# Split weights kept in device memory after group 0 of a GRU and transformer kernel

## What was changed

In group 0 the weights are split as before, and both parts of a chunk are then stored by SyncE's queue to a tensor `w_dram` in device memory; the first Q and K chunks, split by the recurrence, are stored too. In groups 1 to 3 ScalarE, VectorE and `raw` take no part in split steps: GpSimd waits until the place is free and brings both parts there by two DMAs on its own queue, 512 KB each. TensorE waits on one of six semaphores of those loads. Some split steps stand a little earlier in the list: F2 block 0 in all groups, F1 block 1 and V of the first visit in groups 1 to 3.

```diff
yield from mix(fp(0, 0) + outs,
                        [ln(4, "scale") + ln(5, "norm"), ln(4, "lturn", "shift") + ln(5, "scale"),
                         ln(4, "halve") + ln(5, "lturn", "shift"), ln(5, "halve"), ln(6, "gate"), ln(7, "gate")],
-                       [[]] + split(g, ("F2", 0), 0, 1))
+                       split(g, ("F2", 0), 0, 1))
         yield from mix(fo(0, 0) + fp(1, 0),
                        [ln(6, "norm"), ln(6, "scale"), ln(6, "lturn", "shift") + ln(7, "norm"),
                         ln(6, "halve") + ln(7, "scale"), ln(7, "lturn", "shift"), ln(7, "halve")],
-                       [[]] + split(g, ("F1", 1), 0) + [[]] + split(g, ("F1", 1), 1))
+                       split(g, ("F1", 1), 0, 1) if g else [[]] + split(g, ("F1", 1), 0) + [[]] + split(g, ("F1", 1), 1))
         yield from fp(0, 1)
         yield from mix(fo(0, 1) + fo(1, 0), split(g, ("F2", 1), 0, 1) + [[], []] + split(g, ("F1", 2), 0, 1))
         yield from fp(1, 1)
@@ -885,7 +885,7 @@
 
     def first_projections(g):
         yield from mix([("P", g, 0, j) for j in range(8)], ln_slots(g, 1, [4, 5, 6, 7]) if g else [],
-                       [[]] * 3 + split(g, ("V", 0), 0) + [[]] + split(g, ("V", 0), 1))
+                       split(g, ("V", 0), 0, 1) if g else [[]] * 3 + split(g, ("V", 0), 0) + [[]] + split(g, ("V", 0), 1))
         yield ("bv", g, 0)
 
     def all_steps():
@@ -920,7 +920,18 @@
     ln_steps = [st for st in steps if st[0] == "norm"]
     ln2_place = {st: n for n, st in enumerate(st for st in ln_steps if st[2] == 2)}
     fp_place = {st: n for n, st in enumerate(st for st in unit_steps if st[0] == "Fp")}
-    split_steps = [st for st in steps if st[0] == "split"]
+
+    split_steps = [st for st in steps if st[0] == "split" and st[1] == 0]
+    load_steps = [st for st in steps if st[0] == "split" and st[1]]
+    RING = 6
+
+    def quad(name):
+
+        return (name[0], VISITS[name[1]]) if name[0] in "QKVO" else name
+
+    kept_weights = [(st[2], st[3]) for st in split_steps if st[2][1] != len(VISITS) - 1 or st[2][0] not in "QKVO"]
+
+    kept_weights[2:2] = [(("Q", 0), 0), (("Q", 0), 1), (("K", 0), 0), (("K", 0), 1)]
 
     turned = {"PE": [st for st in steps if st[0] == "turn" and HALVES.index((st[2], st[3] // 2)) >= len(HALVES) - 2]}
     turned["DVE"] = [st for st in steps if st[0] == "turn" and st not in turned["PE"]]
@@ -990,6 +1001,8 @@
         s_unit, s_act_took, s_dve_took = sem("s_unit"), sem("s_act_took"), sem("s_dve_took")
         s_raw = [sem(f"s_raw{i}") for i in range(RAW)]
         s_w_hi, s_w_lo = sem("s_w_hi"), sem("s_w_lo")
+        s_w_kept, s_w_here = ([sem(f"s_w_{n}{i}") for i in range(RING)] for n in ("kept", "here"))
+        w_dram = nc.dram_tensor("w_dram", [len(kept_weights), 2, P, 2 * W], F32R, kind="Internal").ap()
         s_score, s_turned, s_head = sem("s_score"), sem("s_turned"), sem("s_head")
         s_max, s_less, s_exp, s_sum, s_rec, s_prob = (sem(f"s_{n}") for n in ("max", "less", "exp", "sum", "rec", "prob"))
         s_pT = {"PE": sem("s_pT_copied"), "DVE": sem("s_pT")}
@@ -1068,9 +1081,28 @@
             return (done("V", g, len(VISITS) - 1, TILES - 1), done("Fp", g, 0, 1, HQ - 1),
                     done("Fp", g, 1, 1, HQ - 1), done("Fp", g, 2, 1, HQ - 1))[i]
 
-        def chunk_ready(g, name, part):
-
-            return place[("split", g, name, part)] + 1
+        def home(name):
+
+            what, i = name
+            return {"Q": wq, "K": wk, "V": wv, "O": wo, "F1": F1_IN[i % 4], "F2": F2_IN[i % 4]}[what]
+
+        def wait_chunk(eng, g, name, part):
+
+            st = ("split", g, name, part)
+            if g == 0:
+                eng.wait_ge(s_w_lo, split_steps.index(st) + 1)
+            else:
+                m = load_steps.index(st)
+                eng.wait_ge(s_w_here[m % RING], 32 * (m // RING + 1))
+
+        def wait_kept(eng, st):
+
+            _, g, name, _ = st
+            upto = len(kept_weights) if g else kept_weights.index((name, 0)) if (name, 0) in kept_weights else \
+                len([c for c in kept_weights[:2] + kept_weights[6:] if split_steps.index(("split", 0, *c)) < split_steps.index(("split", 0, name, 0))]) + 4
+            before = [n for n, c in enumerate(kept_weights[:upto]) if home(c[0]) is home(name)]
+            for n in before[-2:]:
+                eng.wait_ge(s_w_kept[n % RING], 32 * (n // RING + 1))
 
         def ln_columns(t):
             return slice(t * P, (t + 1) * P)
@@ -1091,6 +1123,14 @@
                 src, _, k = chunk(name, part)
                 wait(sp, s_w_lo, n - RAW + 1)
                 sp.dma_start(raw[n % RAW][:].rearrange("p (k n) -> p k n", k=k), src).then_inc(s_raw[n % RAW], 16)
+
+            def keep_weights(n):
+                name, part = kept_weights[n]
+                _, dst, k = chunk(name, part)
+                wait(sp, s_w_kept[n % RING], 32 * (n // RING))
+                for i in range(2):
+                    sp.dma_start(w_dram[n, i].bitcast(F32).rearrange("p (k n) -> p k n", k=k), dst[i].bitcast(F32))\
+                        .then_inc(s_w_kept[n % RING], 16)
 
             def load_gate(dst, which, g, t, s):
                 for i in range(2):
@@ -1131,8 +1171,13 @@
             sp.dma_start(b2, ffn_b2.partition_broadcast(P)).then_inc(s_const, 16)
             for st in steps:
                 what, g = st[0], st[1]
-                if what == "split" and place[st] + RAW < len(split_steps):
-                    load_chunk(place[st] + RAW)
+                if what == "split" and g == 0:
+                    n = split_steps.index(st)
+                    if n + RAW < len(split_steps):
+                        load_chunk(n + RAW)
+                    if (st[2], st[3]) in kept_weights:
+                        sp.wait_ge(s_w_lo, n + 1)
+                        keep_weights(kept_weights.index((st[2], st[3])))
                 elif what == "bv":
                     v = st[2]
                     q = VISITS[v]
@@ -1141,6 +1186,9 @@
                         sp.wait_ge(s_dve_took, taken["DVE"][place[before]])
                     sp.dma_start(bv, qkv_b[2 * INNER + q * W:2 * INNER + (q + 1) * W].partition_broadcast(P))\
                         .then_inc(s_bv, 16)
+                    if g == 0 and v == 0:
+                        for n in range(2, 6):
+                            keep_weights(n)
                 elif what == "scale":
                     n = ln_n(st)
                     if st[2] == 2:
@@ -1177,7 +1225,20 @@
             pool.wait_ge(s_fill, 3)
             for st in steps:
                 what, g = st[0], st[1]
-                if what == "gate":
+                if what == "split":
+                    if g:
+                        _, _, name, part = st
+                        m = load_steps.index(st)
+                        _, dst, k = chunk(name, part)
+                        wait(pool, s_unit, region_read(g, name, part))
+                        wait(pool, s_w_here[m % RING], 32 * (m // RING))
+                        if g == 1:
+                            wait_kept(pool, st)
+                        n = kept_weights.index((quad(name), part))
+                        for i in range(2):
+                            pool.dma_start(dst[i], w_dram[n, i].rearrange("p (k n) -> p k n", k=k))\
+                                .then_inc(s_w_here[m % RING], 16)
+                elif what == "gate":
                     t = st[3]
                     n, n2 = ln_n(st), ln2_n(g, t)
                     pool.wait_ge(s_dve_took, taken["DVE"][place[("O", g, last_visit(t), t)]])
@@ -1217,12 +1278,13 @@
         def _(act):
             for st in steps:
                 what, g = st[0], st[1]
-                if what == "split":
+                if what == "split" and g == 0:
                     _, _, name, part = st
-                    n = place[st]
+                    n = split_steps.index(st)
                     _, dst, k = chunk(name, part)
                     act.wait_ge(s_raw[n % RAW], 16 * (n // RAW + 1))
                     wait(act, s_unit, region_read(g, name, part))
+                    wait_kept(act, st)
                     nc.scalar.copy(dst[0], raw[n % RAW][:].rearrange("p (k n) -> p k n", k=k)).then_inc(s_w_hi, 1)
                 elif what == "P":
                     _, _, i, j = st
@@ -1440,7 +1502,7 @@
                     (v, hf), (w, hd) = HALVES[i], head_of(j)
                     cols = slice(hf * HALF, (hf + 1) * HALF)
                     if hd % 2 == 0 and (g or v):
-                        pe.wait_ge(s_w_lo, chunk_ready(g, ("QK"[w], v), hd // 2))
+                        wait_chunk(pe, g, ("QK"[w], v), hd // 2)
                     if g and i < 2 and j == 0:
                         pe.wait_ge(s_xlo, place[("norm", g, 1, LATE * hf + LATE - 1)] + 1)
                     weights = (wq, wk)[w]
@@ -1453,7 +1515,7 @@
                     _, _, f, hf, m = st
                     cols = slice(hf * HALF, (hf + 1) * HALF)
```

(11 more changed lines are left out.)

## The computation

```python
# x: (64, 64, 512), cond: (64, 512), f32; D = 512
def _L0(h0, inputs):                      # GRU over 64 steps
    def cell(h, x):
        i_r, i_z, i_n = jnp.split(x @ W_ih + b_ih, 3, axis=-1)
        h_r, h_z, h_n = jnp.split(h @ W_hh + b_hh, 3, axis=-1)
        r, z = jax.nn.sigmoid(i_r + h_r), jax.nn.sigmoid(i_z + h_z)
        n = jnp.tanh(i_n + r * h_n)
        h_new = (1.0 - z) * n + z * h
        return (h_new, h_new)
...
def _L1(x, cond):                         # H = 16 heads of 128, MLP = 2048
    shift1, scale1, gate1, shift2, scale2, gate2 = jnp.split((cond @ ada_w + ada_b)[:, None, :], 6, axis=-1)
    qkv = (( _ln(x) * (1.0 + scale1) + shift1) @ qkv_w + qkv_b).reshape(Bc, Tc, 3, H, DH)
    q, k, v = (qkv[:, :, 0], qkv[:, :, 1], qkv[:, :, 2])
    attn = jax.nn.softmax(jnp.einsum('bthd,bshd->bhts', q, k) * DH ** (-0.5), axis=-1)
    attn_out = jnp.einsum('bhts,bshd->bthd', attn, v).reshape(Bc, Tc, INNER) @ out_w + out_b
    x = x + gate1 * attn_out
    x2 = _ln(x) * (1.0 + scale2) + shift2
    h = jax.nn.gelu(x2 @ ffn_w1 + ffn_b1, approximate=False)
    return x + gate2 * (h @ ffn_w2 + ffn_b2)

x = x + _L0(cond, x)
x = x + _L1(x, cond)
```

## The kernel as it stood

| | |
|---|---|
| time, median of 3 | 2980.93 us |
| profiled execution | 2982.45 us, span 2980.7 us |
| TensorE busy | 2951.5 us (99%), granted clock 0.999 |
| VectorE busy | 1588.7 us (53%) |
| ScalarE busy | 1022.4 us (34%) |
| GpSimd busy | 490.4 us (16%) |
| DMA | 224.42 MB, mean 75 GB/s |
| casts to hi (ScalarE, L1226), 1024 columns | about 1.04 us each, x220 in the trace |
| subtractions to lo (VectorE, L1305) | about 1.22 us each, x220 in the trace |
| SyncE's loads to `raw`, 512 KB each | x224 |

### Its profile

How to read it: one execution, slowest core, us unless ns; L and a number is a source line. 1 busy time by engine, 2 the same in 40 slices (tenths; PEclk the granted TensorE clock), 3 DMA queues, 4 the chain that set the end, 5 groups by cost and what they waited for, 6 DMA issues and landing times.

```text
span 2980.7 us, 49893 instructions
## 1 busy us (share of the span) xinstructions
PE 2951.5 (99%) x20469; PEld 2351.4 (79%) x20469; DVE 1588.7 (53%) x2897; ACT 1022.4 (34%) x1760; POOL 490.4 (16%) x679
## 2 busy tenths in 40 slices
PE   8999999999999999999999999999999999999999
PEld 5776676668888888878888887888888878888887
DVE  3444444445566663565666536656664375565633
ACT  4343443443222343332223434222343342223432
POOL 2233323330000220220002204000121040002202
PEclk9999999999999999999999999999999999999999
DMA  5311111123111232321212224112233141122321
GB/s 160 101 40 47 43 40 44 43 66 95 37 61 61 93 103 82 109 81 50 66 61 88 97 78 142 43 51 71 68 102 101 50 138 54 44 79 79 110 71 64
DMA packets 158728, 224.42 MB, mean 75 GB/s; under 512 B 15148, under 2 KB 89924, under 8 KB 158500
## 3 DMA queue, kind: packets, MB, share of 16 engines
q1 hardware_dynamic: 157540, 220.44, 23.5%
q10 hardware_dynamic: 960, 0.79, 0.1%
HBM read 195.67 MB, written 25.43 MB: 74 GB/s over the span
## 4 chain that ended last, share of the span: by engine, by line
issue 36%; PE 34%; POOL 5%; DMA 1%; DVE 1%; SPq 0%; ACT 0%; POOLq 0%; DVEq 0%; ACTq 0%
PE ps_n_u L1430 11%; PE ps_r_u L1430 10%; PE ps_hT_u L1430 10%; PE ps_z_u L1496 1%; POOL y L1185 1%; POOL y L1211 1%; PE ps_gi_z_pv L1523 1%; POOL y L1188 1%; POOL xr L1205 1%; DMA gt<-gate_dram 1%; DMA res_dram<-xr 1%; POOL rstd L1199 0%; POOL veps L1195 0%; POOL y L1214 0%; POOL shift_by L1202 0%
## 5 line engine op out<-in xcount | busy, mean ns | idle before, releaser
L1185 POOL TENSOR_TENSOR y<-y,gt 128x512 f32<-128x512 f32 x32 | 45.0, 1407 | 1337.7 <-DVE y L1372 1336.0
L1430 PE MATMUL ps_hT_u<-xnT_hi,shared_hi 128*128 128x512 f32 (+1 forms) x704 | 244.6, 395 | 1.2 <-PEq L93 1.2
L1430 PE MATMUL ps_r_u<-xnT_hi,shared_hi 128*128 128x512 f32 (+1 forms) x688 | 238.2, 392 | 0.0
L1345 DVE STREAM_TRANSPOSE pT<-soft 32x128 f32<-32x128 f32 x768 | 232.1, 302 | 10.5
L1430 PE MATMUL ps_n_u<-xnT_hi,shared_hi 128*128 128x512 f32 (+1 forms) x656 | 229.7, 395 | 0.0
L1276 ACT CAST at_hi<-ps_gi_z_pv 128x512 fp32r<-128x512 f32 x64 | 37.5, 586 | 530.8 <-PE ps_xT_pv L1523 530.8
L1430 PE MATMUL ps_hT_u<-xnT_lo,shared_hi 128*128 128x512 f32 (+1 forms) x432 | 167.9, 389 | 0.0
L1430 PE MATMUL ps_r_u<-xnT_lo,shared_hi 128*128 128x512 f32 (+1 forms) x432 | 167.7, 388 | 0.0
L1430 PE MATMUL ps_n_u<-xnT_lo,shared_hi 128*128 128x512 f32 (+1 forms) x416 | 161.6, 388 | 0.0
L1430 PEld LDWEIGHTS ps_hT_u<-xnT_hi,shared_hi 128*128 128x128 f32 x704 | 131.9, 188 | 29.4 <-issue 1.4
L1430 PEld LDWEIGHTS ps_r_u<-xnT_hi,shared_hi 128*128 128x128 f32 x688 | 128.9, 188 | 27.5
(11 more groups left out here) (302 smaller groups left out, 7388.4 us busy)
## 6 DMA issues: line engine op xcount, KB each, us to landing
raw<-in_L_cond_qkv_w_dram SPq DMA_DIRECT2D x120, 512.0 KB, 3.7
raw<-in_L_cond_ffn_w_dram SPq DMA_DIRECT2D x64, 512.0 KB, 3.6
raw<-in_L_cond_out_w_dram SPq DMA_DIRECT2D x40, 512.0 KB, 3.3
xr<-res_dram SPq DMA_DIRECT2D x56, 256.0 KB, 2.8
x_pair<-in_x_dram SPq DMA_DIRECT2D x64, 128.0 KB, 2.7
x_res<-in_x_dram SPq DMA_DIRECT2D x128, 64.0 KB, 2.2
res_dram<-xh SPq DMA_DIRECT2D x128, 64.0 KB, 2.1
gt<-gate_dram SPq DMA_DIRECT2D x64, 128.0 KB, 3.1
```

What stands on the lines that cost most here:

```text
L1185: nc.gpsimd.tensor_tensor(y[:, t, :], y[:, t, :], gt[n2 % 2][:], ALU.mult).then_inc(s_gated, 1)
L1345: last = nc.vector.transpose(to[b * 32:(b + 1) * 32, :, a, :], frm[a * 32:(a + 1) * 32, :, b, :])
L1430: last = nc.tensor.matmul(bank(st)[:] if to is None else to, a(ha, k), w(hw, k), start=(k == 0 and i == 0), stop=(k == KC - 1 and i == 2))
```

## Expected

The prediction took TensorE, busy 597.81 of 600 us, as the bound; stalls of 2.5 and 3 us in each of three groups, less 3 us won, gave +13.5 us and so 2994 us, range 2976 to 3035.

## Measured

Change in run time: +2.1%.

The changed kernel takes 3041.93 us (median of 4 runs, 3040.23 to 3045.99) against 2980.46 us of the kernel before on the same chip: 61.5 us slower, ratio 1.0208, 95% interval 1.0196 to 1.0221. The profiled execution of the changed kernel took 3040.23 us, its span is 3038.2 us.

What follows compares the result with a forecast made beforehand.

Steps and rivals of the forecast that it cites:

- The sign: Whole kernel: slower by 13.5 us; chances 0.65 slower, 0.25 within 0.2%, 0.10 faster by over 0.2%.
- the bound: Behind the recurrence: TensorE, busy 597.81 of 600 us, sets the end; work removed from ScalarE and VectorE is nearly all off-path.
- two stalls in each group: Groups 1 to 3: TensorE waits 2.5 us at the second F1 block and about 3 us at the group's turn.
- The second F1 block: GpSimd issues at 1669.2 us after gate and norm, second copy lands at 1674.6 us; 2.5 us of stall per group.
- the turn of the group: 1820 to 1840 us: four more chunks raise DMA time from 15.6 to 22.3 of 20 us; about 3 us stall each.
- the 311 GB/s: Most the DMA can move, from 243 GB/s at share 0.78 in the busiest stretch; 1.7 us for each further copy.
- the stores of group 0: Group 0: storing its parts beside a DMA share near 0.2 costs nothing.
- The gain of 3 us: Groups 1 to 3: of TensorE's idle time, about 7 us in all, 3 us is won back.
- The fear behind the upper end of the range: GpSimd: slow issues hold up its gates and norms, taking the time from 2994 us up to 3035 us.

## Looking back

### Why the prediction was wrong

**The main cause.** The kernel became 61.5 us slower because in groups 1 to 3 TensorE now waits for weights that come as twice the bytes and straight to their place: 41.4 us of waits for these copies at 15 places, where the kernel before waited 1.5 us for its splits, and 14.9 us more of busy time at a lower clock. In group 1 it took 7 to 11 us from the first issue of such copies until TensorE could go on. With half the bytes in the same number of copies, issued in the same order, the kernel took 2998.61 us instead of 3041.93 us; 43.3 of the 61.5 us hang on the amount.

**The second cause: GpSimd's order.** At V and O (the weights of the attention's values and of its output) the copies are issued as soon as the place is free. At the other three kinds of place (K at the turn, the first F2 block, the second F1 block) it had been free for 11 to 18 us in group 1 when GpSimd came to them behind its gates, norms and sums. These places hold 26.8 of the 41.4 us. With all copies issued by ScalarE their waits are gone, but others grow and the kernel still takes 3026.30 us (one execution), 15.6 us less. The two causes overlap and don't add up: a copy that is late and big enough to make TensorE wait is helped by either cure. Copies also landed 1.2 to 1.8 us earlier on ScalarE's queue, which isn't parted from the order.

**The sign was right, and the bound too.** The prediction said that TensorE, 99.6% busy, is the limit and that work taken off ScalarE and VectorE wins nearly nothing. VectorE lost 194 us and ScalarE 160 us of work, and no gain shows in any group.

**The step that failed: which places stall.** The prediction had two stalls in each group, 2.5 us at the second F1 block and 3 us at the turn, 16.5 us in all. These two measured 6.4 and 12.7 us over the three groups, 19.1 us. But V of the last visit, O of the last visit and the first F2 block, which it didn't look at, stall too: 3.62, 1.33 and 2.55 us in group 1, and 22.3 us over the three groups. For V the trace of before had it in view:

```profile
1610.30 2.00 ACT L1226 CAST shared_lo<-raw 128x1024 fp32r<-128x1024 f32 x2
...
1616.18 1.22 DVE L1305 TENSOR_TENSOR shared_lo<-raw,shared_lo 128x1024 fp32r<-128x1024 f32 x1
...
1617.64 0.73 PE L1430 MATMUL ps_r_u<-shared_lo,xnT_hi 128*128 128x512 f32 x2
```

The casts to hi began at 1610.30 us, the second subtraction to lo ended at 1617.40 us, and TensorE used the weights at 1617.64 us. A quarter of a microsecond was left, with data that already lay in SBUF. The four copies of 512 KB that took its place were begun at 1618.86 us and let TensorE go on at 1629.79 us, 10.9 us later.

**The second F1 block** was seen for the right reason: GpSimd issues its copies only after gate and norm (at 1688.49 us, 11 us after the place came free). The size was in part luck: from its landing times the prediction gets 0.8 us of stall there, and 2.5 us were taken, to cover GpSimd's issuing. TensorE went on 7.0 us after the first issue, where the prediction had 5.4 us for two copies. It measured 2.38, 2.15 and 1.90 us.

**A term mis-sized: the turn of the group.** The prediction took 3 us from the bytes of 20 us. It was 5.84 us at the turn to group 1, and 3.46 and 3.40 us at the next two. At the first, GpSimd issued K's chunk only at 1257.2 us, behind four gates and sums of the group before, and the copies then shared the DMA engines with those of four more chunks (the second of Q and of K, both of V) and with the loads of the ends. The DMA engines weren't slow there: in the windows of 2 us around this wait 304 to 391 GB/s moved, mostly above the 311 GB/s that the prediction took as the most. With the copies issued by ScalarE, which isn't behind these gates, the wait vanished. With SyncE it was 2.25 us although K's chunk was issued at 1259.17 us, later than by GpSimd; why it then took 7.0 us from issue to TensorE instead of 10.5 stays open.

**A term left out: the clock.** After a wait of 5.84 us TensorE ran at half clock, 1.2 GHz, for some 3 us more. The same 20469 matmuls took 14.9 us longer in busy time. Behind each of the eight waits of 2.55 to 5.84 us the window of 20 us reads 0.83 to 0.93; behind six of the seven waits of 1.12 to 2.38 us it reads 0.99 or 1.00. The seventh, of 2.38 us, shares its window with work behind the wait of 2.55 us (0.91), and in windows of 1 us the clock is 1.00 all the way from 1694 to 1702 us. In the kernel with half the bytes the clock stayed at 1.00 after a wait of 1.69 us at the turn to group 1, fell to 0.50 after one of 2.40 us at the turn to group 3, and busy time rose by only 3.7 us. So a stall can cost more than its own length.

**A term set to zero: the stores of group 0.** With group 0 alone changed (its stores, ScalarE's wait for them, and one split step earlier in the list) the kernel took 2985.27 us, 5.5 us more than before (ratio 1.0018, 1.0009 to 1.0028). The mean DMA share of 0.2 that spoke for no cost doesn't show single transfers: in that run GpSimd stood idle for 6.01 us until the data of a gate landed, and TensorE then waited 3.2 us for xn, which needs GpSimd's result.

**The gain of 3 us** that was set against the stalls, from TensorE's idle time, isn't seen in any run.

The fear behind the upper end of the range, slow issues on GpSimd, isn't what made the loss: an issue takes 0.54 to 0.96 us, and with as many issues of half the bytes the kernel took 2998.61 us. With hi and lo joined to one copy of 1 MB where they lie side by side (240 copies instead of 336) it took 3052.42 us, but the layout in device memory changed as well. Nor is GpSimd's queue as such the main thing: with the same copies on SyncE's queue the kernel took 3032.69 us, and they landed after 4.9 to 6.9 us instead of 5.5 to 7.4 us. Open are some 6 us between the kernel that stores the parts and reads none back (2985.27 us) and the one that reads back only the hi parts (2991.33 us, one execution), of which 4.6 us are waits for copies; and why joining the copies of hi and lo made the kernel slower.

### What to carry to other kernels

Here a buffer that was filled ahead, and needed 2.3 us of engine work for a chunk to reach its place, couldn't be replaced by a copy straight to the place without loss, though the engines saved were at half load. List every place where the old data is released shortly before the new data is used, and set the whole transfer, not its mean bandwidth, against that gap. Where the engine that issues the copies takes its steps in order, count from when it gets there and not from when the place is free. Where a trace shows a hand-over just in time (0.24 us left for V here), that is the first place to price. On a kernel bound by TensorE, add the slow clock behind a long wait to the wait itself.

### What the runs showed of the hardware

- A wait of 5.84 us sent TensorE to 1.2 GHz, and its next 3 us of work ran there; a wait of 1.69 us at the same place didn't, and one of 2.40 us at the turn to group 3 in the same kernel as the latter did.
- The same 512 KB as float32r on GpSimd's queue takes 2.3 times the packets of float32 (112896 against 48384) and a third more engine time (22.4% against 16.8%), at the same landing times and nearly the same kernel time (3041.93 and 3038.50 us, the latter one execution). As float32 on SyncE's queue the copies take 112896 packets too, but 17.2% of the engines' time.
- A copy of 64 KB to 16 of the 128 partitions costs three times as much engine time for a byte as one of 512 KB to all 128 (0.40% against 0.13% of the engines for each MB); copies of 256 KB to all 128 cost 0.13% too. Whether the size or the partitions make it isn't parted.
- A 512 KB copy landed 3.3 to 3.7 us after issue in the kernel before (medians of the loads to `raw`) and 5.5 to 7.4 us on GpSimd's queue in the changed kernel, where four or more are often issued together (4.9 to 6.9 us on SyncE's queue, 3.7 to 6.0 us on ScalarE's). The DMA engines moved up to 391 GB/s in a window of 2 us at the first turn.
